# A selective-scan stage: C rows broadcast by DMA, scan inputs in two pairs of banks, every product added by TensorE

### Which function is being tuned?

```python
dt = softplus(dt_low @ w_dt + b_dt) * (DT_MAX - DT_MIN) + DT_MIN
A = -exp(A_log)                                   # 256 channels x 16 states
def step(h, inp):                                 # one token t of a sequence of 37
    dtt, ut, bt, ct = inp
    dA = dtt[:, :, None] * A
    inp_term = einsum('bdn,bn,bd->bn', dA, bt, ut)
    h = exp(dA) * h + inp_term[:, None, :]
    y = einsum('bdn,bn->bd', h, ct) + Dp * ut
    return h, y
```

### What does the change do?

C is written to DRAM once, and SyncE loads each row of it back, broadcast to 128 partitions, into a ring of four rows in SBUF (the first two rows in one transfer). The three-part split of C, TensorE's broadcasts of it and ScalarE's copies go away. The input term uses banks 3 and 4 for even rows and 5 and 6 for odd ones, so TensorE writes row n after the scans of row n - 2. GpSimd makes the lower products of rows 2, 4, 6, 8, 10 and 12, and no pair sums; TensorE adds every upper product itself.

```diff
@@ -229,13 +228,13 @@
 
         BA = 4
         RING = 6
-        (u, dt, dtu, spa, spb, bT, cT, inpT, rest, barA, hs, hc, du) = views(
+        CROWS = 4
+        (u, dt, dtu, spa, spb, bT, cT, inpT, rest, barA, hs, hc, du, cb) = views(
             (P, (2, NT)), (P, (2, NT)), (P, (2, NT)), (P, (2, NT)), (P, (2, NT)),
             (NS, (NT,)), (NS, (NT,)), (NS, (NT,)), (96, (NT,)),
-            (P, (BA, NT)), (P, (2, 2, NT)), (P, (RING, NT)), (P, (2, NT)))
-        cb_sb = scratch[:, SCR_CB:SCR_CB + 2 * NT].rearrange("p (b n) -> p b n", b=2)
+            (P, (BA, NT)), (P, (2, 2, NT)), (P, (RING, NT)), (P, (2, NT)), (P, (CROWS, NT)))
+        rows_c = nc.dram_tensor("rows_c", (NS, NT), F32, kind="Internal").ap()
         inp3 = sb("inp3", [96, NT], BF16)
-        c3 = sb("c3", [96, NT], BF16)
         a_neg = sb("a_neg", [P, 2, NS])
         zerosb = sb("zerosb", [P, 512], BF16)
 
...
@@ -351,7 +351,10 @@
         block = ctx.enter_context(nc.Block())
 
         YG = [(0, 1), (2, 3), (4,)]
-        BY_POOL = (3, 7, 11)
+        BY_POOL = (2, 4, 6, 8, 10, 12)
+
+        def rows_landed(eng, n):
+            eng.wait_ge(cb_in[n % 2 if n >= 2 else 0], 16 * (n // 2 + (n % 2 == 0)) if n >= 2 else 16)
 
         def low_product(eng, n):
             if n in BY_POOL:
@@ -449,6 +452,17 @@
             sp.dma_start(xg[NT:XROWS, :].rearrange("(p r) d -> p (r d)", r=2).rearrange("p (q w) -> p q w", w=2 * XGW // 4),
                          zeros[0:(XROWS - NT) // 2, 0:2 * XGW // 4].unsqueeze(1).broadcast_to(
                              [(XROWS - NT) // 2, 4, 2 * XGW // 4])).then_inc(xg_in, 16)
+            sp.wait_ge(b_c_ready, 2)
+            sp.dma_start(rows_c, cT).then_inc(rows_out, 16)
+            sp.wait_ge(rows_out, 16)
+            sp.dma_start(cb[:, 0:2, :], rows_c[0:2, :].unsqueeze(0).broadcast_to([P, 2, NT])).then_inc(cb_in[0], 16)
+            for n in range(2, NS):
+                rows_landed(sp, max(n - 2, 0))
+                if n >= CROWS:
+                    low_product(sp, n - CROWS)
+                    sp.wait_ge(hcp_ready, n - CROWS + 1)
+                sp.dma_start(cb[:, n % CROWS, :], rows_c[n].unsqueeze(0).broadcast_to([P, NT])).then_inc(cb_in[n % 2], 16)
+
             for t in range(NTILE):
                 sp.wait_ge(xn_ready, 3 * NTILE + t + 1)
                 sp.dma_start(xg[t * P:t * P + ROWS[t], 0:D], xn[0:ROWS[t], t, :]).then_inc(xg_in, 16)
@@ -574,39 +588,25 @@
                     pool.dma_start(acc[q][3 * P * z:3 * P * (z + 1), :].rearrange("(p r) d -> p r d", r=3),
                                    zeros[:, :].unsqueeze(1).broadcast_to([P, 3, D])).then_inc(acc_done[q], 16)
 
-            pool.wait_ge(c_part, 1)
-            nc.gpsimd.tensor_tensor(rest[32:32 + NS, :], cT, c3[0:NS, :], ALU.subtract).then_inc(c_rest, 1)
-            pool.wait_ge(c_part, 2)
-            nc.gpsimd.tensor_tensor(rest[64:64 + NS, :], rest[32:32 + NS, :], c3[32:32 + NS, :], ALU.subtract).then_inc(c_rest, 1)
             pool.wait_ge(inp_part, 1)
-            pool.wait_ge(c_rest, 2)
             nc.gpsimd.tensor_tensor(rest[32:32 + NS, :], inpT, inp3[0:NS, :], ALU.subtract).then_inc(inp_rest, 1)
-            pool.wait_ge(c_part, 3)
             pool.wait_ge(inp_part, 2)
             nc.gpsimd.tensor_tensor(rest[64:64 + NS, :], rest[32:32 + NS, :], inp3[32:32 + NS, :], ALU.subtract).then_inc(inp_rest, 1)
             pool.wait_ge(inp_rest, 2)
 
-            for n in range(NS):
-                pool.wait_ge(cb_ready, n + 1)
+            for n in range(NS - 1):
+                rows_landed(pool, n)
                 if n in BY_POOL:
                     pool.wait_ge(scanned, 2 * n + 1)
-                    pool.wait_ge(hc_used, n - 2)
-                    nc.gpsimd.tensor_tensor(hc[:, n % 3, :], hs[:, n % 2, 0, :], cb_sb[:, n % 2, :],
+                    if n >= 3:
+                        pool.wait_ge(hc_used, n - 2)
+                    nc.gpsimd.tensor_tensor(hc[:, n % 3, :], hs[:, n % 2, 0, :], cb[:, n % CROWS, :],
                                             ALU.mult).then_inc(hcg_ready, 1)
                 pool.wait_ge(scanned, 2 * n + 2)
-                if n == NS - 1:
-                    break
                 if n >= 3:
-                    if n % 2:
-                        pool.wait_ge(pair_ready, (n - 1) // 2)
-                    else:
-                        pool.wait_ge(pair_used, (n - 2) // 2)
-                nc.gpsimd.tensor_tensor(hc[:, 3 + n % 3, :], hs[:, n % 2, 1, :], cb_sb[:, n % 2, :],
+                    pool.wait_ge(upper_used, n - 2)
+                nc.gpsimd.tensor_tensor(hc[:, 3 + n % 3, :], hs[:, n % 2, 1, :], cb[:, n % CROWS, :],
                                         ALU.mult).then_inc(hcp_ready, 1)
-                if n % 2:
-                    pool.wait_ge(hcp_ready, n + 1)
-                    nc.gpsimd.tensor_tensor(hc[:, 3 + n % 3, :], hc[:, 3 + n % 3, :], hc[:, 3 + (n - 1) % 3, :],
-                                            ALU.add).then_inc(pair_ready, 1)
 
             def passed():
                 pool.sem_inc(pool_passed, 1)
@@ -791,8 +791,6 @@
             act.wait_ge(bc_mm, 1)
             nc.scalar.copy(bT.rearrange("p (b n) -> p b n", b=2), PS[0:NS, 4:6, 0:HALF]).then_inc(b_c_ready, 1)
             nc.scalar.copy(cT.rearrange("p (b n) -> p b n", b=2), PS[32:32 + NS, 4:6, 0:HALF]).then_inc(b_c_ready, 1)
-            act.wait_ge(b_c_ready, 2)
-            nc.scalar.copy(c3[0:NS, :], cT).then_inc(c_part, 1)
             act.wait_ge(a_ring_ready, 1)
             act.wait_ge(a_ring_ready, 2)
             for n in range(NS):
@@ -806,24 +804,13 @@
                                          dt[:, c, :].rearrange("p (b t) -> p b t", b=B)[:, :, 1:T], ACT.Exp,
                                          scale=a_neg[:, c, n:n + 1]).then_inc(barA_ready, 1)
                 if n == 0:
-                    act.wait_ge(c_rest, 1)
-                    nc.scalar.copy(c3[32:32 + NS, :], rest[32:32 + NS, :]).then_inc(c_part, 1)
                     act.wait_ge(inp_ready, 1)
                     nc.scalar.copy(inp3[0:NS, :], inpT).then_inc(inp_part, 1)
-                    act.wait_ge(c_rest, 2)
-                    nc.scalar.copy(c3[64:64 + NS, :], rest[64:64 + NS, :]).then_inc(c_part, 1)
-                if n == 1:
                     act.wait_ge(inp_rest, 1)
                     nc.scalar.copy(inp3[32:32 + NS, :], rest[32:32 + NS, :]).then_inc(inp_part, 1)
-                act.wait_ge(cb_mm, n + 1)
-                if n >= 2:
-                    low_product(act, n - 2)
-                    act.wait_ge(hcp_ready, n - 1)
-                nc.scalar.copy(cb_sb[:, n % 2, :], PS[:, 5:7, :].rearrange("p b n -> p (b n)")[:, 0:NT]).then_inc(cb_ready, 1)
                 if n == 1:
                     act.wait_ge(inp_rest, 2)
                     nc.scalar.copy(inp3[64:64 + NS, :], rest[64:64 + NS, :]).then_inc(inp_part, 1)
-
 
             def keep_scanned(p):
                 for b in ((0, 1), (2,))[p]:
...
@@ -1244,7 +1230,7 @@
             dve.wait_ge(b_c_ready, 1)
             nc.vector.tensor_tensor(inpT.rearrange("p (b n) -> p b n", b=2), PS[0:NS, 6:8, 0:HALF],
                                     bT.rearrange("p (b n) -> p b n", b=2), ALU.mult).then_inc(inp_ready, 1)
-            IB = PS[:, 3:5, :].rearrange("p b n -> p (b n)")[:, 0:NT]
+            IB = [PS[:, 3 + 2 * q:5 + 2 * q, :].rearrange("p b n -> p (b n)")[:, 0:NT] for q in range(2)]
             for n in range(NS):
                 dve.wait_ge(ib_mm, n + 1)
                 for c in range(2):
@@ -1254,17 +1240,17 @@
                         dve.wait_ge(hcp_ready, n - 1)
                     elif n >= 2:
                         low_product(dve, n - 2)
-                    nc.vector.tensor_tensor_scan(hs[:, n % 2, c, :], barA[:, k % BA, :], IB, 0.0, ALU.mult, ALU.add).then_inc(scanned, 1)
+                    nc.vector.tensor_tensor_scan(hs[:, n % 2, c, :], barA[:, k % BA, :], IB[n % 2], 0.0, ALU.mult, ALU.add).then_inc(scanned, 1)
                 if n not in BY_POOL:
-                    dve.wait_ge(cb_ready, n + 1)
+                    rows_landed(dve, n)
                     dve.wait_ge(scanned, 2 * n + 1)
                     if n >= 3:
                         dve.wait_ge(hc_used, n - 2)
-                    nc.vector.tensor_tensor(hc[:, n % 3, :], hs[:, n % 2, 0, :], cb_sb[:, n % 2, :], ALU.mult).then_inc(hc_ready, 1)
+                    nc.vector.tensor_tensor(hc[:, n % 3, :], hs[:, n % 2, 0, :], cb[:, n % CROWS, :], ALU.mult).then_inc(hc_ready, 1)
             dve.wait_ge(scanned, 2 * NS)
-            dve.wait_ge(pair_ready, NS // 2 - 1)
+            dve.wait_ge(upper_used, NS - 3)
             for x in (slice(0, 2 * P), slice(2 * P, NT)):
-                nc.vector.tensor_tensor(hc[:, 3 + (NS - 1) % 3, x], hs[:, (NS - 1) % 2, 1, x], cb_sb[:, (NS - 1) % 2, x],
+                nc.vector.tensor_tensor(hc[:, 3 + (NS - 1) % 3, x], hs[:, (NS - 1) % 2, 1, x], cb[:, (NS - 1) % CROWS, x],
```

(56 more changed lines are left out.)

### What does the profiler show before the change?

How to read it: one execution, slowest core, us unless ns; L and a number is a source line. 1 busy time by engine, 2 the same in 40 slices (tenths; PEclk the granted TensorE clock), 3 DMA queues, 4 the chain that set the end, 5 groups by cost and what they waited for, 6 DMA issues and landing times.

```text
span 455.4 us, 8793 instructions
## 1 busy us (share of the span) xinstructions
PE 411.8 (90%) x2952; PEld 325.9 (72%) x2952; DVE 261.5 (57%) x653; ACT 145.5 (32%) x362; POOL 166.5 (37%) x135
## 2 busy tenths in 40 slices
PE   8999999879984999999989876878999899999993
PEld 6675567656774999999956465657667688888872
DVE  1648878866821111112264789998676566565545
ACT  1030077863210112111204785652511123223310
POOL 2008834430173000001460378884000155664560
PEclk9999999999995999999998999999999999999998
DMA  8872094001193368783341000000105667778553
GB/s 270 227 184 84 7 343 162 3 1 55 42 377 111 135 208 290 255 291 136 105 129 64 20 1 0 1 1 1 55 20 156 170 158 184 194 183 192 112 123 102
DMA packets 29884, 58.66 MB, mean 129 GB/s; under 512 B 5806, under 2 KB 19421, under 8 KB 27549
## 3 DMA queue, kind: packets, MB, share of 16 engines
q1 hardware_dynamic: 24189, 46.01, 31.9%
q0 software_dynamic: 5664, 12.25, 10.6%
HBM read 45.66 MB, written 12.59 MB: 128 GB/s over the span
## 4 chain that ended last, share of the span: by engine, by line
PE 60%; DVE 17%; issue 7%; ACT 5%; another core or an unknown queue 3%; DMA 3%; SPq 2%; DVEq 1%; POOL 1%; POOLq 0%; ACTq 0%
PE PS L1877 11%; PE PS L1737 8%; PE PS L1746 7%; PE PS L1892 6%; DVE scratch L1257 4%; PE PS L1958 3%; PE PS L1529 3%; PE PS L1813 2%; PE PS L1692 2%; ACT scratch L708 2%; DMA ident<-in_ident 2%; PE PS L1546 2%; PE PS L1964 2%; DVE xn L904 2%
## 5 line engine op out<-in xcount | busy, mean ns | idle before, releaser
L1877 PE MATMUL PS<-xT,w1s 128*128 128x296 f32 x224 | 60.7, 415 | 0.0
L1877 PEld LDWEIGHTS PS<-xT,w1s 128*128 128x128 f32 x224 | 41.3, 190 | 11.2 <-issue 0.2
L1737 PE MATMUL PS<-scratch,w0up 128*128 128x144 f32 (+1 forms) x256 | 38.7, 312 | 9.0 <-DVE scratch L1167 8.6
L1257 DVE TENSOR_TENSOR_SCAN scratch<-scratch,PS 128x592 f32<-128x592 f32 x32 | 42.5, 1369 | 4.0 <-PE PS L1820 3.9
L617 POOL DMA_INDIRECT scratch<-xg,idx_nxt x18 | 17.9, 996 | 73.5 <-DVE idx_nxt L1396 39.5
L1737 PEld LDWEIGHTS PS<-scratch,w0up 128*128 128x128 f32 x256 | 36.9, 200 | 10.9 <-DVE scratch L1167 9.5
L1184 DVE COPY scratch<-PS 128x144 f32<-128x144 f32 (+1 forms) x16 | 5.1, 320 | 64.9 <-PE PS L1746 64.9
L769 ACT ACTIVATE scratch<-PS 128x288 f32<-128x288 f32 (+1 forms) x32 | 13.8, 430 | 77.2 <-PE PS L1737 77.2
L1892 PE MATMUL PS<-w1s,scratch 128*128 128x256 f32 (+1 forms) x140 | 34.8, 382 | 2.0 <-DVE h L1300 1.1
L1746 PE MATMUL PS<-scratch,w0dn 128*128 128x144 f32 (+1 forms) x256 | 35.2, 296 | 0.0
L1746 PEld LDWEIGHTS PS<-scratch,w0dn 128*128 128x128 f32 x256 | 34.4, 190 | 0.0
(11 more groups left out here) (338 smaller groups left out, 790.9 us busy)
## 6 DMA issues: line engine op xcount, KB each, us to landing
w0dn<-in_w0dn SPq DMA_DIRECT2D x9, 1024.0 KB, 5.1
w0up<-in_w0up SPq DMA_DIRECT2D x9, 1024.0 KB, 6.2
w0dn<-in_w SPq DMA_DIRECT2D x16, 384.0 KB, 3.4
by_expert<-zeros SPq DMA_DIRECT2D x2, 1920.0 KB, 13.5
w1s<-in_w SPq DMA_DIRECT2D x14, 256.0 KB
w1s<-in_w SPq DMA_DIRECT2D x14, 128.0 KB, 3.2
w0up<-in_patchesT SPq DMA_DIRECT2D x6, 296.0 KB, 3.9
scratch<-by_expert POOLq DMA_DIRECT2D x8, 192.0 KB
```

The costliest lines, as they stand in the source:

```text
L1257: nc.vector.tensor_tensor_scan(hs[:, n % 2, c, :], barA[:, k % BA, :], IB, 0.0, ALU.mult, ALU.add).then_inc(scanned, 1)
L1737: last = mm(PS[:, z, (f % 2) * width:(f % 2 + 1) * width], w0up[:, s, c, f * P:(f + 1) * P], xeT[:, s, c, 0:width], start=c == 0, stop=c == 1)
L1877: last = mm(PS[:, 2 * n + j, 0:HALF], w1s[:, s, w:w + F1], xT[:, c, half(n)], start=c == 0, stop=c == 1)
```

### What were the times without the change?

| | us |
|---|---|
| median of 3 runs (454.80 to 456.16) | 454.84 |
| the profiled execution: its own time | 457.22 |
| the profiled execution: span in the trace | 455.4 |
| PE / DVE / ACT / POOL busy over the span | 411.8 / 261.5 / 145.5 / 166.5 |
| stretch 284.8 to 297.9 (four rows): PE / DVE / ACT / POOL busy of 13.1 | 9.64 / 12.58 / 7.92 / 11.34 |
| the copy of C out of PSUM (ACT, line 793): start, length | 254.44, 0.64 |
| first and last scan: start | 258.83, 312.3 |
| four transfers of zeros and weights, us from issue to landing: 296 KB, 384 KB, 1,024 KB, 1,920 KB | 3.9, 3.4, 6.2, 13.5 |

### What happened to the run time?

The edit saved 1.6% of the run time.

| | before | after |
|---|---|---|
| median of 10 runs, us (lowest to highest) | 455.65 (454.80 to 457.79) | 448.86 (447.75 to 450.19) |
| ratio to before, 95% interval | | 0.9844 [0.9823, 0.9866] |
| profiled execution: its time / span in the trace, us | 457.22 / 455.4 | 450.26 / 448.5 |

By the medians the kernel is faster by 6.8 us, 1.5%; the ratio, taken of the means, says 1.6%. The ends of the two traces are alike: from the first statistics after the scan to the end 138.3 us pass in both (455.4 - 317.08 and 448.5 - 310.20). All that was gained lies ahead of that.

A forecast was written before the change was run, and what follows sets the result against it. VectorE was taken to set the pace of the scan stage; minus 3.3 (loop), 2.4 (head) and 1 (end) sum to minus 6.7, giving 448.1 us, range 444.8 to 452.0.

The forecast's parts named there:

- row prices: VectorE's time per scan row: 3.25 us making its own lower product, 3.17 with GpSimd's and one bank pair, 2.65 with two.
- end: After the last scan: TensorE has its backlog earlier, statistics start about 2.4 us later instead of 3.4, minus 1 us.
- The loop: Row 3 to the last scan: seven rows at 3.25, five at 2.65, row 15's scans; 38.7 us for 42.0, minus 3.3.
- TensorE and GpSimd close to the pace: Each two rows, TensorE needs 5.4 us and GpSimd 5.3, below VectorE's 5.9; may cost some of the gain.
- The head: Rows 0 to 2: C through DRAM lands by 262.7, row 3 starts at 269.3 rather than 271.67, minus 2.4 us.
- The rival: At the head, first C rows take 13.5 us; row 0's product 8.6 later, about 456.8 us; slower, chance 0.07.

### Why was the prediction right in sum, and which step of it failed?

**Main cause.** The scan loop is paced by VectorE, and the second pair of input banks together with three more lower products on GpSimd take waits and work from it: 4.7 of the 6.8 us by which the scan stage, from the first scan to the first statistics of y, became shorter (59.90 in a second profile of the kernel before, 53.05 after). With the two undone together, and C still loaded by DMA and no pair sums made, the stage took 57.78 us and the kernel 452.48; four rows of the loop took 12.91 us instead of 11.59, where the kernel before takes 13.11. The banks are the larger part: they alone shorten the stage from 57.78 to 55.13 us, and the products bring it to 53.05. The products without the banks are worth next to nothing (57.60), because a row that VectorE no longer multiplies then shows the 0.52 us in which TensorE writes the next row's input. The forecast's own row prices held this: 3.25 us for a row that VectorE multiplies, 3.17 for one that GpSimd does with one pair of banks, 2.65 with two. The other 2.1 us of the stage (59.90 to 57.78) came with C by DMA and without pair sums, 1.5 in the head and 0.6 in the loop; no run undid either of these two alone.

**The sum.** Forecast 448.1 us, a gain of 6.7; measured 448.86 against 455.65, a gain of 6.8. By parts of the scan stage, in us; in both profiles of the table TensorE's clock fell to half in the head. Row 3 is counted in the head here, and was 0.1 us dearer by the forecast (3.25 for 3.17):

| | forecast | before, second profile | after | difference |
|---|---|---|---|---|
| head: first scan to row 4's first scan | -2.3 | 17.69 | 15.60 | -2.1 |
| loop: to the last lower product | -3.4 | 38.72 | 34.79 | -3.9 |
| end: to the first statistics | -1.0 | 3.49 | 2.66 | -0.8 |
| sum | -6.7 | 59.90 | 53.05 | -6.8 |

**The loop.** The forecast took seven rows at 3.25 us, five at 2.65 and a last one from the time measured before. The mechanism held; the term was 0.5 too small, as two rows take 5.79 us and not 5.9: the scans of neighbouring rows overlap by about 0.1 us once no wait lies between. But not all of it is banks and products. By the row prices these two are worth 2.8 us here (9 x 3.25, 2 x 3.17 and 2.65 before; 6 x 3.25 and 6 x 2.65 after), and measured they gave 3.3 (38.12 us with both undone, 34.79 with both). The other 0.6 are the pair sums, which had cost VectorE something: three of its products took 0.95 us (0.94 once) beside a pair sum of GpSimd, 0.74 to 0.77 elsewhere in the loop, and with no pair sums made all took about 0.75. The forecast named no price for this and had it only because it started from the time measured before. GpSimd's timeline before (L608 there is the pair sum) and VectorE's:

```profile
282.79 1.43 POOL L608 TENSOR_TENSOR scratch<-scratch 128x592 f32<-128x592 f32 x1
```

```profile
283.90 0.95 DVE L1263 TENSOR_TENSOR scratch<-scratch 128x592 f32<-128x592 f32 x1
```

The Trainium skill, page "SBUF — State Buffer", section "Who interferes with whom", states that a VectorE instruction with two SBUF inputs contends with a GpSimd instruction that reads SBUF, and that one with a single SBUF input, outside VectorE's two-port modes, does not. The traces agree: after the change GpSimd's products take 1.43 to 1.48 us beside scans, which read one operand from PSUM, and 1.82 to 1.85 beside a VectorE product of two SBUF operands. GpSimd's timeline after the change, a lower product (L603) beside scans and an upper one (L608) beside VectorE's product:

```profile
274.26 1.44 POOL L603 TENSOR_TENSOR scratch<-scratch 128x592 f32<-128x592 f32 x1
...
278.09 1.83 POOL L608 TENSOR_TENSOR scratch<-scratch 128x592 f32<-128x592 f32 x1 [0.98 <-DVE scratch L1243]
```

**TensorE and GpSimd close to the pace.** The forecast reckoned 5.4 and 5.3 us of their work in each two rows, against 5.9 for VectorE, and feared that this would cost some of the gain. It did not: TensorE worked off its backlog of the head at 2.55 us a row, 5.1 for two, without a pause until about 285 us, and as row n's broadcast is two rows ahead, no scan after row 2's waited. GpSimd's three products took 4.7 us, as two of them ran beside scans, and it was idle about 1 us in each two rows.

**The head: the step that failed.** The forecast let C's way through DRAM set the head: row 0's product at 262.7 us, on a span in which the first scan starts at 258.83, then rows 1 and 2 without a wait. In fact C was early. The write, put at about 2.5 us without a row that shows one, landed in 1.6; the load of two rows, put at 5.1 as for 1,024 KB, landed in 3.7; and row 0's product, at 259.73 us, started at once after the scans. What held the head up was TensorE: at half clock from 258 to 264 us it spent 4.47 us on ten matmuls that take 2.32 at full clock, and with the Dp * u term (2.51 us) ahead of it, it reached row 2's broadcast so late that VectorE waited 2.87 us. With rows 2 and 3 broadcast ahead of the Dp * u term, and the clock fallen as before, the wait was 0.64 us, the stage 2.2 us shorter and the kernel at 446.47 us. That the head still gained 2.1, close to the forecast 2.3, comes from the other side: with a fall in its own head the kernel before takes a scan stage longer by 1.65 us than in its first profile, from which the forecast was made and in which the clock had fallen ahead of the scan. Against that first profile the head gained only 0.4 us (16.01 to 15.60). So the size of this term was met by luck: two things that the forecast did not have balanced.

**The rival.** The slower end, C rows landing as late as the slowest transfer (13.5 us), did not come near: loads of one row landed in 3.2 us (median), 3.9 at most. Its sum was also a little too dear: 255.1 + 2.5 + 13.5 is 271.1 and not 271.3, 8.4 us later than 262.7, which gives 456.5 us and not 456.8.

**What stays open.** Whether the head would lose its wait at full clock in the order of the change. Idle matmuls in TensorE's gaps ahead of the scan brought the median to 446.35 us, but in the execution that was profiled the clock fell all the same, for a shorter time, and row 2's scan waited 1.58 us.

### What carries over to other kernels?

Where an engine's instruction both reads a PSUM buffer and paces the loop, a second buffer is worth the write that hides behind nothing else; check whether another instruction of the loop covers that write now, since taking this instruction away will uncover it. A loop that has slack on the engine that feeds it can still start late: put what the first iterations need ahead of the work that only has to be done some time, as the 2.2 us for the moved Dp * u term show. And before two profiles are subtracted, look where the clock fell in each.

### What did the runs show of the hardware?

The clock's fall ahead of or in the scan stage moves from one execution to the next: in the same kernel it stood at 240 to 245 us in one profile and at 256 to 260 in another. The longest pause of TensorE in the 7 us ahead of the fall at 258 was 0.86 us; from 254 to 256 it was busy 1.14 of 2 us. In the changed kernel, and in four of the five variants of it that were run, the clock stayed at half speed through about three stretches of 2 us, in the kernel before through fewer than two; why it lasts longer was not tried. Work without a pause did not keep the clock up: with idle matmuls in the gaps TensorE was busy 2.00 of 2 us in every stretch from 250 to 260, and the clock fell between 260 and 262 (0.84, then 0.50).

Loading one row of 2,368 bytes from DRAM into 128 partitions, 296 KB, landed in 3.2 us (median of 14), about as fast as plain loads in the same trace (14 of 128 KB 3.2, six of 296 KB 3.7, 16 of 384 KB 3.6; others of 128 to 384 KB took 2.6 to 5.3), while VectorE's scans took 1.37 us each before (no transfers beside them) and 1.365 after (with them).
